# Four small prologue loads of a graph network kernel, issued by ScalarE's queue instead of SyncE's

## The edit

The loads of conv1's weights, of the vectors, of the message weights and of their bias are issued by ScalarE, ahead of everything else in its program, and no longer by SyncE. Their sizes, their destinations, their semaphores and the order among them stay.

```diff
             load_x0(0)
-            sp.dma_start(staged[:, W_CONV1, :], conv_in[:, W_CONV1, :]).then_inc(wconv1_loaded, 16)
-            sp.dma_start(vec[:, :], vec_in).then_inc(vec_loaded, 16)
             load_x0(1)
-            sp.dma_start(wm[:, :], msg_in).then_inc(wmsg_loaded, 16)
-            sp.dma_start(msg_bias[:, :], msg_bias_in).then_inc(bias_loaded, 16)
             sp.dma_start(staged[:, W_ODD:W_EVEN, :], conv_in[:, W_ODD:W_EVEN, :]).then_inc(wodd_loaded, 16)
             sp.dma_start(staged[:, W_EVEN:IN_CONV, :], conv_in[:, W_EVEN:IN_CONV, :]).then_inc(weven_loaded, 16)
             load_mask(0, 0)
...
+            act.dma_start(staged[:, W_CONV1, :], conv_in[:, W_CONV1, :]).then_inc(wconv1_loaded, 16)
+            act.dma_start(vec[:, :], vec_in).then_inc(vec_loaded, 16)
+            act.dma_start(wm[:, :], msg_in).then_inc(wmsg_loaded, 16)
+            act.dma_start(msg_bias[:, :], msg_bias_in).then_inc(bias_loaded, 16)
             hi_weights("conv1")
             take_x(0, 0)
             take_h1(0, 0)
```

## What the kernel has to compute

```python
def layer(x, mask):                       # x: 16 x 512 x 128, mask: 16 x 512 x 512
    xc = transpose(x, (0, 2, 1))
    h = relu(bn1(conv1d(xc, conv1_w)))            # 1 tap
    h = bn2(conv1d(h, conv2_w, pad=8))            # 17 taps
    x_conv = transpose(relu(h + xc), (0, 2, 1))
    s = x @ w_se.T + b_se                         # 3 coordinates
    A = exp(-squared_distances(s)) * mask
    msg = relu(x @ w_msg.T + b_msg)
    x_nmp = A @ msg
    gi = concat([x_conv, x_nmp]) @ w_ih.T + b_ih
    gh = x @ w_hh.T + b_hh
    r, z = sigmoid(gi_r + gh_r), sigmoid(gi_z + gh_z)
    return (1 - z) * tanh(gi_n + r * gh_n) + z * x
out = layernorm(x + layer(x, mask))
```

## The kernel as it stood

| | us |
|---|---|
| time, median of 3 runs | 338.93 (337.76 to 339.02) |
| the profiled execution's own time | 339.67 |
| its span in the trace | 337.9 |
| TensorE busy | 322.9 (96%) |
| VectorE busy | 253.5 (75%) |
| ScalarE busy | 212.9 (63%) |
| GpSimd busy | 172.6 (51%) |
| TensorE's share of the chain that ended last | 90% |

### One profiled run, no edit

One profiled execution on the slowest core, in us unless ns is written; L12 is line 12 of the kernel. 1 busy time (PEld: TensorE's weight loads), 2 busy tenths in 40 slices (PEclk: granted clock), 3 DMA queues, 4 the chain that ended last, 5 costly groups with the idle time before them and its releaser, 6 DMA issues.

```text
span 337.9 us, 5571 instructions
## 1 busy us (share of the span) xinstructions
PE 322.9 (96%) x1929; PEld 282.0 (83%) x1929; DVE 253.5 (75%) x478; ACT 212.9 (63%) x390; POOL 172.6 (51%) x245
## 2 busy tenths in 40 slices
PE   8699999999999999999999999999999999999960
PEld 5588878998899988999889988999889998898850
DVE  1799959977796778877697668877698767977462
ACT  3757438593776937586585937668375947667243
POOL 4423581482935835475744927367455738246003
PEclk9979999999999999999999999999999999999995
DMA  6800640064002530064000630035200440002001
GB/s 181 346 2 2 240 144 1 3 217 157 0 0 80 172 126 0 0 193 181 3 0 11 233 132 3 0 133 153 89 3 0 157 155 0 2 1 65 0 0 62
DMA packets 11931, 27.42 MB, mean 81 GB/s; under 512 B 896, under 2 KB 9472, under 8 KB 9856
## 3 DMA queue, kind: packets, MB, share of 16 engines
q1 hardware_dynamic: 11904, 27.08, 23.1%
HBM read 22.88 MB, written 4.19 MB: 80 GB/s over the span
## 4 chain that ended last, share of the span: by engine, by line
PE 90%; DVE 3%; DMA 2%; ACT 2%; issue 1%; SPq 1%; POOL 1%; ACTq 0%; POOLq 0%; DVEq 0%
PE ps_ac L431 6%; PE ps_ac L433 6%; PE ps_ac L432 6%; PE ps_b L431 5%; PE ps_b L433 5%; PE ps_b L432 5%; PE ps_ma L431 5%; PE ps_ma L433 5%; PE ps_ma L432 4%; PE ps_acc L431 4%; PE ps_acc L433 4%; PE ps_acc L432 4%; PE ps_dist L504 4%; PE ps_misc L431 4%; PE ps_misc L433 4%; PE ps_misc L432 4%
## 5 line engine op out<-in xcount | busy, mean ns | idle before, releaser
L781 ACT ACTIVATE ps_dist<-ps_dist 128x512 f32<-128x512 f32 x64 | 36.4, 579 | 30.7 <-PE ps_dist L504 29.7
L1366 POOL TENSOR_TENSOR att_lo<-att,att_hi 128x512 fp32r<-128x512 f32 x28 | 36.2, 1293 | 12.0 <-ACT att_hi L789 12.0
L431 PE MATMUL ps_ac<-ph_hi,w_hi 128*128 128x256 f32 x136 | 39.8, 293 | 1.9 <-DVE ph_lo L1051 1.9
L433 PE MATMUL ps_ac<-ph_hi,w_lo 128*128 128x256 f32 x136 | 39.4, 289 | 0.0
L432 PE MATMUL ps_ac<-ph_lo,w_hi 128*128 128x256 f32 x136 | 39.1, 288 | 0.0
L1359 POOL TENSOR_TENSOR x_lo<-x,x_hi 128x512 fp32r<-128x512 f32 x10 | 13.3, 1332 | 31.9 <-ACT x_hi L719 31.9
L433 PE MATMUL ps_b<-ph_hi,w_lo 128*128 128x256 f32 x104 | 29.5, 283 | 0.0
L431 PE MATMUL ps_b<-ph_hi,w_hi 128*128 128x256 f32 x104 | 29.4, 283 | 0.0
L432 PE MATMUL ps_b<-ph_lo,w_hi 128*128 128x256 f32 x104 | 29.4, 283 | 0.0
L1376 POOL TENSOR_TENSOR conv_part<-x,a_part 128x512 f32<-128x512 f32 x12 | 16.5, 1374 | 24.7 <-DVE a_part L1060 20.0
L803 ACT ACTIVATE xc_hi<-ps_b 128x512 fp32r<-128x512 f32 x8 | 4.8, 601 | 38.2 <-DVE ps_b L1086 38.2
(11 more groups left out here) (243 smaller groups left out, 1093.5 us busy)
## 6 DMA issues: line engine op xcount, KB each, us to landing
mask<-in_maskT SPq DMA_DIRECT2D x16, 1024.0 KB, 4.8
out_dram<-staged SPq DMA_DIRECT2D x16, 256.0 KB, 2.2
x<-in_xT SPq DMA_DIRECT2D x5, 512.0 KB, 4.5
staged<-in_xT SPq DMA_DIRECT2D x2, 512.0 KB, 3.7
staged<-in_conv SPq DMA_DIRECT2D x1, 576.0 KB, 7.3
staged<-in_gate SPq DMA_DIRECT2D x1, 576.0 KB, 3.6
x<-in_xT SPq DMA_DIRECT2D x2, 256.0 KB, 3.5
staged<-in_conv SPq DMA_DIRECT2D x1, 512.0 KB, 6.4
```

The costliest lines, as they stand in the source:

```text
L431: nc.tensor.matmul(dst, lhs_hi, rhs_hi, start=start, stop=False)
L433: return nc.tensor.matmul(dst, lhs_lo, rhs_hi, start=False, stop=stop)
L781: nc.scalar.activation(ps_dist[:, c % 2, :], ps_dist[:, c % 2, :], ACT.Exp, scale=-1.0).then_inc(kern_made, 1)
L1366: tt(att_lo[:, k, :], att[:, c // 2 % 2, :], att_hi[:, k, :].bitcast(F32), ALU.subtract).then_inc(even_att_lo_made, 1)
```

## Timing with the edit

The edit cost 0.54% of the run time.

| | before | changed |
|---|---|---|
| time, median of 8 runs each, us | 338.98 (337.16 to 340.14) | 340.53 (339.92 to 342.01) |
| ratio of times, 95% interval | | 1.0054 (1.0033 to 1.0075) |
| profiled execution's own time, us | 339.67 | 340.38 |
| its span, us | 337.9 | 338.6 |
| TensorE's first split product starts, us | 15.53 | 17.67 |

The kernel became about half a per cent slower. Of 31 runs of the kernel before, timed with the experiments, 12 took 337.2 to 338.0 us (mean granted clock 0.987 to 0.988) and 19 took 338.4 to 340.0 us (17 of them at 0.982 to 0.985, two at 0.991), so its single runs lie up to 2.8 us apart without any change.

What follows compares the result with a forecast made beforehand. The prediction took waits through SyncE's queue, behind the large weight loads, to bound the kernel until the first product at 15.53 us, then PE. 338.9 - 0.7 - 0.25 x 0.85 gave about 338.0 us, range 336.7 to 339.2.

Steps and rivals of the forecast that it cites:

- no change beyond half a per cent: Whole kernel: time stays within 0.5% of before, chance 0.74; faster by over 0.5% had 0.20, slower 0.06.
- the message weights, issued earlier too, let PE's messages start 0.26 us sooner: Prologue, ahead of the first product: earlier message weights start PE's messages 0.26 us sooner, and what hangs on them moves along.
- the four issues that the forecast counted as a cost: ScalarE's queue, ahead of its table load: four added issues, about 1.9 us; ScalarE ready near 4 us instead of 3.7, costing nothing.
- The first term: Before the first product: of the large loads' 1.9 us, only ScalarE's 0.47 us wait for the sums before its roundings is gained.
- The second term: Before the first product: message weights issued earlier let PE's messages start sooner, a gain of 0.26 us.
- Little more can be kept: At 24 to 28 us VectorE is fully busy and the chain crosses ScalarE and VectorE, so little beyond about 0.7 us stays.
- That upside: First products, 16.8 to 20.5 us: a shorter idle stretch may soften the low clock, costing about 1.7 us of PE; given 0.25.
- The way to slower: Prologue: small loads compete with x's first half, first convolution late, second low-clock stretch of 1.7 us or more; 340.8 us, slower 0.06.

## Review

### Why the prediction was wrong

The forecast was 338.0 us, range 336.7 to 339.2, with no change beyond half a per cent as the likeliest case. Measured were 340.53 us against 338.98, ratio 1.0054 (1.0033 to 1.0075).

**The cause.** With the four small loads on ScalarE's queue, SyncE issued its large weight loads 1.9 us earlier, at 1.72 and 2.22 us, just when ScalarE issued the message weights and the bias (1.73 and 2.24 us). These two, 66 KB each, then took 6.4 and 8.3 us to land instead of 3.9 and 3.6. VectorE waited 4.30 us for the bias, and its order holds the convolution's work behind that addition, so TensorE's first split product started at 17.67 us instead of 15.53. With the large loads held back to their old issue times by tiny loads, and nothing else undone, the two landed in 3.2 and 3.5 us and the time was 338.96 us (0.999 of before, 0.9965 to 1.0015). With the two put back on SyncE's queue ahead of the large loads, and the other two small loads left on ScalarE's, the kernel took 337.35 us (0.996, 0.9938 to 0.9982). In both runs the masks and the second pair's x, which follow the large weights in SyncE's queue, were issued later as well, so it is not shown which of all these loads took how much from the bias.

**The step that failed** was "the message weights, issued earlier too, let PE's messages start 0.26 us sooner". The messages started 1.56 us later, at 8.19 us instead of 6.63. The bias, which had no term in the forecast, came later still: VectorE's addition of it, the message sum, started at 10.66 us instead of 7.84. The forecast took the time from issue to landing for a property of the load. Here it went by what else was in flight: on ScalarE's queue the bias took 3.2 us with a head start of 1.5 us on the first large load, 3.5 us with 1.4 us, 4.7 us with 0.5 us, and 8.3 us when that load went out first. In one queue, the four issues that the forecast counted as a cost were also the head start. The Trainium skill, page "DMA: Bandwidth & Descriptors", section "Issuing engines are not separate DMA queues", says that loads issued by different engines run on the same 16 DMA engines and interleave, and that issuing from several engines saves only the issue time. The traces agree: the large loads were issued 1.9 us earlier, and the DMA engines show a busy share of 1.02 from 4 to 9 us in the changed kernel, 0.88 before. The same page of the Trainium skill, section "Queues, rings and completion order", says that each DMA engine takes turns between the queues that have work, by packets; no run here shows single turns.

**What was right.** The large weights did land 1.8 us earlier (9.6 against 11.45 us), and ScalarE was ready at 4.01 us, as estimated, with its table load behind its four issues. That cost nothing, as forecast: with the large loads held back it was ready at 3.99 us, and the time was that of before. But the large weights were then no longer what ended last. Two chains meet at the first product. In the traces it starts 4.1 us after the large weights land, where they are the later (11.45 to 15.53 before, 10.54 to 14.62 with the large loads held back), or 7.0 to 7.1 us after the message sum starts, where that is the later: 10.66 to 17.67 in the changed kernel, 6.50 to 13.62 with the message weights and the bias put back on SyncE's queue, 8.18 to 15.19 with conv1's weights and the vectors put back instead. With only the queue changed and all loads issued at the old times, the two are level: the large weights land at about 11.0 us, the message sum starts at 7.97, and the product at 15.10. The forecast had both chains in its sum, 0.47 us for the earlier large weights and 0.26 us for the earlier messages. The first term was near: with the message sum left at 7.84 us, the product would start at about 14.9 us, 0.6 us earlier than before, as an estimate from these 7.0 to 7.1 us. The second term had the wrong sign, and the chain that it stood for set the start.

**"Little more can be kept"** was wrong too. VectorE was indeed busy throughout 24 to 28 us, but the whole program moves with its first product. Span less that start was 322.4 us in the three traces where a stretch at the low clock lay over the first products (before, with conv1's weights and the vectors put back, and with only the queue changed), and 320.9 to 321.0 us in the three where it did not. So a start that is 4.05 us earlier (13.62 with the message weights and the bias put back, 17.67 in the changed kernel) is kept in full. The stretch costs 1.4 us; the forecast put 1.7 us of TensorE's time on it and let perhaps half through. In the changed kernel TensorE idled from 6.2 to 8.2 us, waiting for the message weights; the granted clock was low (0.57) from 9 to 13 us, over work that did not set the end, and full again at the first products. That upside came, but not by the shorter idle stretch ahead of the product that the forecast named: TensorE idled 1.11 us there with conv1's weights and the vectors put back, and the clock fell over the first products; it idled 1.59 us there with the large loads held back, and the clock stayed full. What decides where the stretch falls stays open. The later start outweighed the gain: +2.14 - 1.4 = +0.7 us between the two profiled executions. The medians differ by more, 1.55 us, because the profiled execution of before lies 0.69 us above its median and that of the changed kernel 0.15 us below.

**The way to slower** that the forecast named, competition for the DMA engines, was the right kind. That its 340.8 us came close to what was measured is luck: it stood for a second stretch at the low clock (338.9 + 1.7 would be 340.6), and the changed kernel's stretch cost nothing. It named the wrong loads, too: the first convolution, which needs the first half of x, was on time (4.46 us in both traces), and the message weights and the bias were late. Its chance of 0.06 was far too low: the bias had only 1.1 us between its landing (6.8 us) and its use (7.84 us), and the message weights had nothing, as TensorE already waited 0.26 us for them.

### What to carry to other kernels

A small load issued ahead of large ones in one queue has a head start, and moving it to a second queue can give that up. In this kernel a head start of 0.9 us on the second queue was enough for the message weights (3.3 us to land), and 0.5 us cost the bias 1.1 us. Before freeing a queue's slots, list for every load its issue, its landing and its first use, and ask which of the others will now be in flight beside it. When two chains meet at the work that sets the end, work out both: shortening one is worth at most the distance to the other, and nothing if it lengthens that other.

### What the runs showed of the hardware

A 66 KB load took between 3.1 us (issued 1.9 us ahead of the first large load) and 8.3 us (issued 0.5 us behind it) to land in the same prologue.

With all loads issued at about the old times and only the small ones on ScalarE's queue, the two large ones landed in 5.9 and 6.9 us instead of 6.4 and 7.3, by one trace each; that the small ones' leaving their queue did this is not shown.

One kernel can have the stretch at the low clock in one execution and not in another. With the large loads held back, four of ten runs took 337.4 to 337.6 us at a mean clock of 0.987 to 0.989, the profiled one among them, whose windows show full clock from 4 to 32 us; the other six took 338.9 to 339.2 us at 0.983 to 0.984. That those six had it over the first products is inferred from their mean clock, as none of them was profiled.
